# State-space stage ahead of its scan loop: a new order on four engines, and step lengths from one Softplus

### What does this kernel compute?

```
u, res = split(x @ W_in, [256])                  # 256 channels each
u = silu(conv1d(u, conv_w, 4 taps) + conv_b)
delta, Bm, Cm = split(u @ W_x, [64, 80])         # 64, 16, 16
delta = softplus(delta @ W_dt + b_dt)            # step lengths, 256 channels
s[t] = exp(delta[t] * A[n]) * s[t-1] + delta[t] * Bm[t, n] * u[t]   # n = 0..15, A = -exp(A_log)
y[t] = sum over n of s[t] * Cm[t, n]
y = (y + D * (sum over n of the last s)) * silu(res)
x = x + y @ W_out
```

### Which lines change?

The part ahead of the loop is written in another order. Half 0 goes ahead of half 1 on every engine, the gates come first, and the last taps stand behind the first half's narrow product.

- B, C and the step-length rows come out of one narrow product of 128 rows for each half: 64 rows for the step lengths, and B and C twice (`wx_all`, filled by POOL).
- The step lengths are one Softplus activation with bias for each half and block (`softened`), in place of Exp, Ln and three DVE passes a block.
- B and C are kept as float32r: rounded by an ACT copy in partitions 64 to 127 (`narrow_in`), of which DVE turns the upper 32 into the remainder (`rest_of`). The spread is a matmul with one column of `fold`, read 128 times over 64 rows (`row`); `fold` holds two identities, one above the other, in partitions 64 to 127.
- exp(A_log) moves into layer 1's expert stage, behind the router's exponential (`scalar_rates`).
- The product of block 1, half 1 (`driven`) stands behind the loop's first product. Three spins stand ahead of the second half's step lengths.
- The bf16 selectors are neither loaded nor kept (1024 KB); memory tiles move accordingly.

The diff, cut to its core (blocks taken out stand in the listing above):

```diff
--- before
+++ after
@@ -883,6 +883,7 @@
             if n == 3 and self.kind == "gelu":
                 self.exponentials(act, 1, k.logit)
+                rates(act)
             self.hidden(act, n)
...
@@ -1215,35 +1214,27 @@
         k = self.k
         k.arrived(pe, "mamba")
-        k.arrived(pe, "selectors")
         pe.wait_ge(*self.pad_ready.upto(1))
         pe.wait_ge(*self.taps_ready.upto(2))
-        for h in range(2):
...
-                          start=True, stop=True).then_inc(self.dt_done.sem, 1)
+        pe.wait_ge(*self.turn.xT_ready.upto(1))
+        self.gate_inputs(pe, 0)
+        self.convolve(pe, 0, 0)
+        pe.wait_ge(*self.turn.xT_ready.upto(2))
+        self.gate_inputs(pe, 1)
+        self.convolve(pe, 0, 1)
+        self.convolve(pe, 1, 0)
         pe.wait_ge(*self.fill_ready.upto(1))
-        self.narrow(pe, 6, k.wx3, 96, self.bc_done)
-        pe.wait_ge(*self.bc_ready.upto(1))
-        pe.wait_ge(*self.z_ready.upto(2))
+        self.narrow(pe, 0)
+        self.convolve(pe, 1, 1)
+        self.steps_of(pe, 0)
+        self.narrow(pe, 1)
+        spin(k, pe, 7, 3)
+        self.steps_of(pe, 1)
+        pe.wait_ge(*self.bc_ready.upto(2))
         for s in range(2):
+            pe.wait_ge(*self.delta_ready.upto(3))
             self.spread_b(pe, s)
+            pe.wait_ge(*self.delta_ready.upto(4))
             self.spread_c(pe, s)
         for s in range(self.steps):
             if s + 2 < self.steps:
...
@@ -1287,14 +1278,35 @@
-    def narrow(self, pe, bank, w, rows, done):
...
-            m.then_inc(done.sem, 1)
+    def convolve(self, pe, h, o):
+        k = self.k
+        for tap in range(self.K):
+            m = pe.matmul(k.ps[:, 2 * o + h, :], k.mb_taps[:, tap, o * P:(o + 1) * P],
+                          k.xpad[:, 4 * h:4 * h + 4, tap:tap + P], start=tap == 0, stop=tap == self.K - 1)
+        m.then_inc(self.conv_done.sem, 1)
+    def gate_inputs(self, pe, h):
+        k = self.k
+        for c in range(2):
+            pe.matmul(k.ps[:, 6 - 2 * c + h, :], k.mb_win[:, (2 + c) * P:(3 + c) * P],
+                      k.xpad[:, 4 * h:4 * h + 4, self.K - 1:self.K - 1 + P], start=True, stop=True)                .then_inc(self.in_done.sem, 1)
+    def narrow(self, pe, h):
+        k = self.k
+        pe.wait_ge(*self.gate_ready.upto(2 * h + 2))
+        pe.wait_ge(*self.u_ready.upto(2 * h + 2))
+        for c in range(2):
+            m = pe.matmul(k.ps[:, 4 + h, :], k.wx_all[:, c, :], k.u[:, c, h * HALF:(h + 1) * HALF], start=c == 0, stop=c == 1)
+        m.then_inc(self.dl_done.sem, 1)
+    def steps_of(self, pe, h):
+        k = self.k
+        pe.wait_ge(*self.dl_ready.upto(h + 1))
+        for c in range(2):
+            pe.matmul(k.ps[:, 2 * c + h, :], k.mb_wdt[:, c * P:(c + 1) * P], k.dlT[:, h * HALF:(h + 1) * HALF],
+                      start=True, stop=True).then_inc(self.dt_done.sem, 1)
     def spread_b(self, pe, s):
...
@@ -1302,9 +1314,11 @@
         if s:
             pe.wait_ge(*self.dbu_done.upto(s))
         for h in range(2):
-            m = pe.matmul(k.ps[:, h, :], k.sel[:, s % self.N * P:(s % self.N + 1) * P], k.bc3[:, h * HALF:(h + 1) * HALF],
-                          start=True, stop=True)
+            m = pe.matmul(k.ps[:, h, :], self.row(s % self.N), k.bc[:, h * HALF:(h + 1) * HALF], start=True, stop=True)
         m.then_inc(self.b_done.sem, 1)
+    def row(self, j):
+        return self.k.fold[64:128, j:j + 1].to_broadcast([64, P])
...
@@ -1332,35 +1342,20 @@
     def scalar(self, act):
         k = self.k
-        for h in range(2):
...
-            act.activation(k.sp[:, c, :], k.sp[:, c, :], ACT.Ln, bias=k.one_col).then_inc(self.lg_ready.sem, 1)
+        self.gates(act, 0)
+        self.convolved(act, 0, 0)
+        self.gates(act, 1)
+        self.convolved(act, 0, 1)
+        self.convolved(act, 1, 0)
+        self.narrow_in(act, 0)
+        self.convolved(act, 1, 1)
+        self.softened(act, 0)
+        self.narrow_in(act, 1)
+        self.softened(act, 1)
         act.wait_ge(*self.started.upto(1))
         self.decay(act, 0)
         self.spread_in(act, 0)
+        act.wait_ge(*self.started.upto(2))
         self.decay(act, 1)
         for s in range(self.steps):
             act.wait_ge(*self.scanned.upto(s + 1))
...
@@ -1373,6 +1368,40 @@
             if s + 1 < self.steps:
                 self.spread_in(act, s + 1)
+    def scalar_rates(self, act):
+        k = self.k
+        k.arrived(act, "mamba")
+        act.activation(k.a_exp[:, :, :], k.a_log[:, :, :], ACT.Exp).then_inc(self.a_exp.sem, 1)
+    def convolved(self, act, h, o):
+        k = self.k
+        act.wait_ge(*self.conv_done.upto(2 * h + o + 1))
+        j = k.col["conv_b"] + o
+        act.activation(k.u[:, o, h * HALF:(h + 1) * HALF], k.ps[:, 2 * o + h, :], ACT.Silu,
+                       bias=k.cols[:, j:j + 1]).then_inc(self.u_ready.sem, 1)
+    def gates(self, act, h):
+        k = self.k
+        for c in range(2):
+            act.wait_ge(*self.in_done.upto(2 * h + c + 1))
+            act.activation(k.gate[:, c, h * HALF:(h + 1) * HALF], k.ps[:, 6 - 2 * c + h, :], ACT.Silu)                .then_inc(self.gate_ready.sem, 1)
+    def softened(self, act, h):
+        k = self.k
+        for c in range(2):
+            act.wait_ge(*self.dt_done.upto(2 * h + c + 1))
+            j = k.col["b_dt"] + c
+            act.activation(k.delta[:, c, h * HALF:(h + 1) * HALF], k.ps[:, 2 * c + h, :], ACT.Softplus,
+                           bias=k.cols[:, j:j + 1]).then_inc(self.delta_ready.sem, 1)
+    def narrow_in(self, act, h):
+        k = self.k
+        at = slice(h * HALF, (h + 1) * HALF)
+        act.wait_ge(*self.dl_done.upto(h + 1))
+        act.activation(k.dlT[:, at], k.ps[0:64, 4 + h, :], ACT.Copy).then_inc(self.dl_ready.sem, 1)
+        act.activation(k.bc[:, at], k.ps[64:128, 4 + h, :], ACT.Copy).then_inc(self.bc_rounded.sem, 1)
     def decay(self, act, s):
         k, c = self.k, s // self.N
         act.activation(k.dA[s % 2][:, :, 1:S], k.delta[:, c, :].rearrange("p (b t) -> p b t", t=S)[:, :, 1:S],
...
@@ -1393,38 +1422,22 @@
         k, c_ = self.k, self.k.dchain
         dve.wait_ge(*self.a_exp.upto(1))
         c_.step(dve.tensor_scalar(k.a_neg[:, :], k.a_exp[:, :, :].rearrange("p c n -> p (c n)"), -1.0, None, ALU.mult))
-
...
-            c_.step(dve.memset(k.dA[c][:, :, 0:1], 0.0))
         c_.settle()
-        dve.sem_inc(self.started.sem, 1)
+        dve.wait_ge(*self.u_ready.upto(4))
+        self.rest_of(dve, 0)
+        self.driven(dve, 0, 0)
+        self.driven(dve, 1, 0)
+        self.rest_of(dve, 1)
+        self.driven(dve, 0, 1)
+        dve.wait_ge(*self.gate_ready.upto(4))
         for s in range(self.steps):
             dve.wait_ge(*self.b_done.upto(s + 1))
             if s:
                 dve.wait_ge(*self.scanned.upto(s))
             dve.tensor_tensor(k.dbu, k.ps[:, 0:2, :].rearrange("p a n -> p (a n)"), k.du[:, s // self.N, :], ALU.mult)\
                 .then_inc(self.dbu_done.sem, 1)
+            if s == 0:
+                self.driven(dve, 1, 1)
             dve.wait_ge(*self.dbu_done.upto(s + 1))
             dve.wait_ge(*self.dA_ready.upto(s + 1))
             if s >= 2:
@@ -1441,6 +1454,22 @@
             token_stats(k, dve, k.x, range(4 * h, 4 * h + 4))
             after.variance(dve, h)
+    def rest_of(self, dve, h):
+        k = self.k
+        at = slice(h * HALF, (h + 1) * HALF)
+        dve.wait_ge(*self.bc_rounded.upto(h + 1))
+        dve.tensor_tensor(k.bc_low[:, at], k.ps[96:128, 4 + h, :], k.bc_low[:, at].bitcast(F32), ALU.subtract)\
+            .then_inc(self.bc_ready.sem, 1)
+    def driven(self, dve, c, h):
+        k, at = self.k, slice(h * HALF, (h + 1) * HALF)
+        dve.wait_ge(*self.delta_ready.upto(2 * h + c + 1))
+        dve.tensor_tensor(k.du[:, c, at], k.delta[:, c, at], k.u[:, c, at], ALU.mult).then_inc(self.du_ready.sem, 1)
+        if h:
+            dve.wait_ge(*self.du_ready.upto(c + 3))
+            dve.memset(k.dA[c][:, :, 0:1], 0.0).then_inc(self.started.sem, 1)
     def gated(self, dve, c):
         k, c_ = self.k, self.k.dchain
         j = k.col["ssm_d"] + c
...
@@ -1459,9 +1488,9 @@
         k = self.k
         pool.memset(k.xpad[:, :, 0:self.K - 1], 0.0).then_inc(self.pad_ready.sem, 1)
         k.arrived(pool, "mamba")
-        for j in range(3):
-            t = pool.tensor_copy(k.wx3[:, :, 32 * j:32 * j + 32], k.mb_wx[:, :, 64:96])
-        t.then_inc(self.fill_ready.sem, 1)
+        pool.tensor_copy(k.wx_all[:, :, 0:96], k.mb_wx)
+        pool.tensor_copy(k.wx_all[:, :, 96:128], k.mb_wx[:, :, 64:96])
+        pool.tensor_tensor(k.fold, k.ident[:, 64:96], k.ident[:, 96:128], ALU.add).then_inc(self.fill_ready.sem, 1)
         for s in range(self.steps):
             pool.wait_ge(*self.scanned.upto(s + 1))
             pool.wait_ge(*self.c_ready.upto(s + 1))
...
@@ -2288,6 +2313,8 @@
         rounded = Arena(ctx.enter_context(nc.sbuf_tensor("rounded", [P, ROUNDED_WORDS], F32R)))
```

(26 more changed lines are left out.)

96 lines of the change are left out of this document (12 added, 84 removed).

### What did one profiled run look like?

One profiled execution on the slowest core, in us unless ns is written; L12 is line 12 of the kernel. 1 busy time (PEld: TensorE's weight loads), 2 busy tenths in 40 slices (PEclk: granted clock), 3 DMA queues, 4 the chain that ended last, 5 costly groups with the idle time before them and its releaser, 6 DMA issues.

```text
span 1048.8 us, 17557 instructions
## 1 busy us (share of the span) xinstructions
PE 945.5 (90%) x6788; PEld 706.2 (67%) x6788; DVE 632.1 (60%) x1294; ACT 488.0 (47%) x1115; POOL 336.1 (32%) x428
## 2 busy tenths in 40 slices
PE   6998999999889999997676878999998989989998
PEld 3555889965665789972222227777767976679897
DVE  6687735378687642233999995545575467862222
ACT  1664434456425544444555542444344437724443
POOL 3751299653266000010465662211220017310000
PEclk9899999999999999999699999999999999999999
DMA  6700011000010011020000001000000000000111
GB/s 122 227 24 11 1 57 38 18 22 2 2 41 1 11 42 41 32 101 20 0 1 0 1 0 41 2 2 1 1 1 1 1 1 2 2 12 21 41 41 31
DMA packets 32277, 26.55 MB, mean 25 GB/s; under 512 B 3580, under 2 KB 28352, under 8 KB 31811
## 3 DMA queue, kind: packets, MB, share of 16 engines
q1 hardware_dynamic: 32195, 25.43, 8.3%
HBM read 24.90 MB, written 0.52 MB: 24 GB/s over the span
## 4 chain that ended last, share of the span: by engine, by line
PE 65%; DVE 25%; issue 4%; ACT 3%; POOL 2%; SPq 0%; DMA 0%; DVEq 0%; POOLq 0%; ACTq 0%
PE banks L870 19%; PE banks L850 14%; DVE work L1432 7%; PE banks L361 4%; DVE banks L1426 4%; PE banks L352 3%; PE banks L1599 3%; PE banks L1607 3%; DVE work L522 2%; PE banks L384 2%; PE banks L1658 2%; PE banks L1646 1%; PE banks L1621 1%; PE banks L1225 1%; PE banks L1589 1%
## 5 line engine op out<-in xcount | busy, mean ns | idle before, releaser
L914 ACT ACTIVATE work<-banks,keep 128x512 f32<-128x512 f32 x236 | 156.9, 687 | 182.2 <-PE banks L850 182.1
L870 PEld LDWEIGHTS banks<-keep,work 128*128 128x128 f32 x1888 | 220.6, 192 | 7.9 <-DVE keep L994 1.9
L870 PE MATMUL banks<-keep,work 128*128 128x128 f32 x1888 | 221.9, 275 | 2.1 <-DVE keep L994 1.3
L994 DVE SCALAR_TENSOR_TENSOR keep<-banks,keep 128x128 f32<-128x128 f32 x256 | 72.1, 344 | 194.7 <-PE banks L870 194.4
L850 PE MATMUL banks<-rounded 128*128 128x512 f32 x672 | 171.2, 401 | 3.2 <-DVE rounded L969 2.6
L850 PEld LDWEIGHTS banks<-rounded 128*128 128x128 f32 x672 | 121.2, 188 | 30.0 <-DVE rounded L969 4.0
L683 ACT ACTIVATE work<-banks,work 128x128 f32<-128x128 f32 (+1 forms) x448 | 121.3, 388 | 32.5 <-DVE work L514 26.9
L149 POOL TENSOR_TENSOR keep<-keep 128x4 f32<-128x4 f32 x26 | 26.8, 1032 | 275.0 <-DVE keep L128 234.8
L1470 POOL TENSOR_TENSOR work<-work,keep 128x1024 f32<-128x1024 f32 x32 | 75.2, 2351 | 92.2 <-DVE work L1432 92.2
L514 DVE TENSOR_REDUCE work<-banks 128x8 f32<-128x1024 f32 (+1 forms) x64 | 69.0, 1077 | 35.3 <-PE banks L352 32.2
L361 PE MATMUL banks<-keep,work 128*128 128x128 f32 (+1 forms) x448 | 64.3, 285 | 10.7 <-DVE work L522 10.5
(11 more groups left out here) (281 smaller groups left out, 1392.9 us busy)
## 6 DMA issues: line engine op xcount, KB each, us to landing
keep<-in_L_ffn_w_dram SPq DMA_DIRECT2D x32, 256.0 KB, 3.0
keep<-in_L_ffn_W_dram SPq DMA_DIRECT2D x16, 256.0 KB, 3.0
keep<-in_L_xattn_Wkv_dram SPq DMA_DIRECT2D x1, 2048.0 KB, 8.2
keep<-in_L_ffn_expert_w_dram SPq DMA_DIRECT2D x8, 128.0 KB, 2.4
keep<-in_L_ffn_expert_w_dram SPq DMA_DIRECT2D x1, 1024.0 KB, 6.6
keep<-in_halves_dram SPq DMA_DIRECT2D x1, 1024.0 KB, 8.7
keep<-in_L_attn_conv_w_dram SPq DMA_DIRECT2D x1, 1024.0 KB, 8.8
keep<-in_ctx_dram SPq DMA_DIRECT2D x1, 960.0 KB, 9.1
```

Source lines behind the costliest of these rows:

```text
L870: m = pe.matmul(k.ps[:, 4 + n % 2, j * P:(j + 1) * P], k.hT[n % 2][:, c, j * P:(j + 1) * P], w2[c], start=c == 0, stop=c == self.nf - 1)
L914: act.activation(k.hT[n % 2][:, c, :], k.ps[:, c, :], self.func, bias=bias, scale=scale)\
L994: ins = dve.scalar_tensor_tensor(acc[:, t, :], k.ps[:, 4 + n % 2, j * P:(j + 1) * P], k.w[:, 8 * t + e:8 * t + e + 1], acc[:, t, :], ALU.m ...
```

### How long did it take before?

| | |
|---|---|
| median of three runs | 1052.23 us |
| profiled execution | 1050.6 us |
| its span, first to last instruction | 1048.8 us |
| mean granted TensorE clock | 0.982 |
| busy: PE, DVE, ACT, POOL | 945.5, 632.1, 488.0, 336.1 us |
| chain that ended last, shares | PE 65%, DVE 25%, issue 4%, ACT 3%, POOL 2% |
| DVE scan (L1432) | 32 instructions, 73.2 us |
| DVE product (L1426) on the chain | 4% of the span |

### What did the forecast say?

Preparation engine by engine (42.2 us), then DVE alone in the loop (3.65 us a step), bound the stage. 1050.6 less 13.9 gave 1036.7; half the 1.6 us distance to the run median was added: 1037.5 us, range 1034.5 to 1042.5.

### Did it help?

Run time went down by 0.87%.

The changed kernel takes 1041.96 us (median of 5 runs, 1040.45 to 1042.79) against 1050.38 beside it: ratio 0.9913, interval 0.9887 to 0.9938. A later set of runs gave 1038.9 us and 0.9879 (0.9851 to 0.9907). The forecast was 1037.5 us, the range 1034.5 to 1042.5: the sign and the range held, and the point was 4.5 us too low.

A forecast was written before the change was run, and what follows sets the result against it.

The forecast's parts named there:

- PE's chain: PE's matmuls ahead of the loop, 0.865 us each: narrow 1 at 20.8 us after the stage's start, steps 1 at 23.3.
- the lower of the two bounds: ACT's Softplus, which had no row: 0.69 us like Silu from below, 1.38 for two passes from above; 0.69 was taken.
- The rival of a dearer switch: On ACT, 1.28 us more behind each table load, or a two-pass Softplus: 2.3 us more, 1039.8 us; chance 0.08.
- The preparation: From PE's stage start to the loop's first scan: that scan moves from 506.26 to 492.4 us, 13.9 us gained.
- The loop at nothing: The loop keeps DVE's 3.65 us a step, as PE's dearer spreads hide in its 0.48 us wait a step.
- The rounded spreads: Single-pass rounded matmuls replace bf16 in each loop step on PE: four cost 0.1 us more, slower weight load perhaps as much.
- One low sum hides in the first steps, as it did before: Argument against the late clock: one PE sum at the low clock level costs the loop's start nothing.
- The slower rival: Loop becomes PE's: a spread costs 0.865 us like plain f32, a step 5.19; 48 us lost, 1085 us; chance 0.04.
- the sum's 1036.7: The profiled execution's 1050.6 us less the 13.9 us gained ahead of the loop.
- the late-clock rival: TensorE's clock returns late at the loop's start: two to four low steps give 3 to 6 us back, 1040.5 to 1043.5; chance 0.14.

The follow-up runs named there:

- Softplus alone: The kernel before with only the step lengths changed, to one Softplus activation a block; 1047.24 us, ratio 0.9945.
- bf16 and spins: The changed kernel with B and C as two bf16 parts, and spins at the loop's start and in its pause; 1036.23 us, ratio 0.9861.
- spins in the pause: The changed kernel with identity matmuls that nobody reads added only in the loop's pause between channel blocks; 1038.19 us, ratio 0.9880.
- the rates back: The changed kernel with exp(A_log) on ACT in the stage again, ahead of the Softplus, with its own table load; 1041.53 us, ratio 0.9896.
- the old order: The changed kernel's instructions without its three spins, PE and ACT in the order of the kernel before, DVE in the new one; 1041.36 us, ratio 0.9889.
- The old order with spins: The old order, with spins added at the loop's start and in its pause; 1041.64 us, ratio 0.9903.
- bf16 alone: The changed kernel with B and C kept as two bf16 parts in place of float32r, no spins added; 1040.58 us, ratio 0.9877.

### Why was the prediction right and wrong?

**PE's chain: right, 0.3 us short.** Narrow 1 was forecast 20.8 us after the stage's start and came after 20.99; steps 1 after 23.3, and came after 23.65. The kinds of two matmuls took 1.71 to 1.91 us from their start to the next kind, where the sum had 1.73 for each; the longest was steps 0 (483.62 to 485.53).

**ACT: right.** One Softplus cost 0.69, the lower of the two bounds, and the decay ended last ahead of the first scan, as forecast. The Trainium skill, page "ScalarE: Activation LUTs", section "Step-by-step: what each stage is for", says that the time for an element is the same for every function; the Softplus and Silu rows agree at 0.69 us. The Trainium skill, same page, section "What ACT_TABLE_LOAD costs", states a drain on top of the load at each switch of tables; it is in none of the rows. Loads of 1.28 us are followed by their activation within 0.02 us, and in the run with one switch more both loads and the 0.23 us between them take 2.83 us in all (485.27 to 488.10). The rival of a dearer switch falls.

**The preparation: right.** 13.27 us came against 13.9 forecast. Softplus alone gave 5.08 in the kernel before; in the changed kernel the rates gave 0.86 (measured by putting them back), the order on PE and ACT 0.1 to 0.3. If these add up, some 7 are left for the merged narrow product, the two rounded parts in place of three, and DVE's order; those were not tried apart.

**The loop at nothing: wrong.** Two terms failed. The rounded spreads were to cost 0.1 to 0.2 us a step; PE's step at the high level is 3.03 us. In the kernel before, what follows the spread at 514.72 stands in PE's timeline as

```profile
515.15 0.59 PE L1315 MATMUL banks<-work,keep 96*128 96x512 bf16 x2
515.58 1.88 PE L1329 MATMUL banks<-work,keep 128*128 128x512 f32 x4
517.30 0.60 PE L1305 MATMUL banks<-work,keep 96*128 96x512 bf16 x2
```

which makes 2.58 a step, so 0.45 more: 0.26 in the two pairs of spreads, 0.19 from the sum to the next spread. That still hides beside 3.65, and the run with bf16 and spins shows that it cost nothing at the high level.

What cost 2.4 us was the low clock, which was carried as a rival at 0.14. The step that failed is "One low sum hides in the first steps, as it did before". Busy time in single microseconds, the kernel before and then the changed one, shows when the clock came back; a mean of 0.81 puts it at 514.4 us, one of 0.78 puts it at 503.4:

```profile
514.00:515.00 1.00, 1.00 (x4) 0.31 (x3) 1.00 (x1) 0.40 (x1) 0.64 (x1) 0.81 0.00 0
```

```profile
503.00:504.00 1.00, 1.00 (x4) 0.72 (x4) 0.18 (x2) 0.91 (x2) 0.86 (x1) 0.78 0.00 0
```

Before, the clock was low for longer, from 497.3 us, and nearly half of that lay under the loop: it came back 8.1 us behind the first scan (506.26), and the loop's first sum still took only 514.72 - 511.62 = 3.10 us. Now it is low from 493.2 us, and comes back 10.0 us behind the first scan. The pairs of spreads at 497.14, the whole first sum and most of the next spread lie in the low stretch, the sum takes 502.85 - 499.14 = 3.71 us, and DVE waits. How far behind the first scan the low level reaches goes with the loss: 8.1 us in the kernel before and with Softplus alone, no late step; 9.6 to 10.5 us with spins in the pause, in the changed kernel (twice) and with the rates back, one step late by 0.5 to 0.9 us; 14.4 us with bf16 and in the old order, two steps late, by 1.9 and 2.2 us together. (The old order with spins does not belong here: there the spins themselves hold the spread up.) So one low sum hides at the loop's start where the clock comes back within it, and not where it is low to its end. What sets the moment at which the clock comes back was not tried.

The rival spoke of the start alone: 1.74 of the 2.45 us were lost behind the pause, which the prediction did not price. There the clock falls before the change too (mean 0.86 from 555 to 580 us, 0.80 after), and the profile before has a second low sum there:

```profile
574.59 3.75 PE L1329 MATMUL banks<-work,keep 128*128 128x512 f32 x4 [4.66 <-DVE work L1452]
578.14 1.06 PE L1305 MATMUL banks<-work,keep 96*128 96x512 bf16 x2
...
579.55 1.88 PE L1329 MATMUL banks<-work,keep 128*128 128x512 f32 x4
```

That was one low sum, and no step was late; the changed kernel has two, at 562.51 and at 568.19, and its clock comes back 6.9 us behind the scan of 564.80, before the change 2.4 us behind that of 576.88. Why the low stretch is longer there now is open. That a sparser PE in the old loop left room (2.58 against 3.03 us a step) is not shown: bf16 alone was late there as well.

**The rest.** The slower rival (spreads at the price of plain f32) is refuted by 0.56 us from pair to pair (506.15, 506.71, 507.27). Of the distance to the median, 0.6 us lie in the preparation, 2.5 in the loop, and 0.7 in the later start and what follows the loop; together they lead from the sum's 1036.7 to the 1040.45 of the profiled execution. The median of that set lies 1.5 us above it, and the forecast had 0.8 for that. That the range held owes something to its width: it was drawn to take in most of the late-clock rival, 1040.5 to 1043.5 us, and there the first median fell; the second, 1038.9, fell beside the forecast.

### What carries over to other kernels?

Where a stage ahead of a loop is made shorter, look at the clock of TensorE over the loop's first steps, and at how far behind the first of them a low stretch reaches: 8.1 us cost nothing here, 10.0 cost 0.7, 14.4 about 2. Look at the pauses inside the loop in the same way. Fill PE's idle time ahead of a tight loop with matmuls that nobody reads, from the first gap on: spins that stand behind an unfilled gap run at the low level (4.21 us here in place of 2.27) and hold up the very work they were to help. Price a replaced chain of passes by each of its parts; here one Softplus a block gave 5 us, and the order in which the halves were written on PE and ACT 0.1 to 0.3 of the preparation.
